# A decoder layer's five engine programs, the same calls interleaved in another sequence

## The chip, the cores and the metric

One core of one Trainium2 chip runs the kernel. The metric is the device time of one execution in microseconds (us), as a median over executions. The core has five engines with a program each: PE (TensorE), ACT (ScalarE), DVE (VectorE), POOL (GpSimd) and SP (SyncE, which here only issues transfers). Each engine runs its own program in the order written, and the programs meet at semaphores.

## The reference

The input x has 32 sequences of 64 tokens with 256 channels, so 2048 tokens in 16 tiles of 128. Three sublayers follow one another, each behind a layer norm and each added to x:

```python
x = x + attn(layernorm(x))    # W_xy; causal conv of width 4; two sigmoid gates;
                              # h = scan(exp(-8*gate_a*softplus(a_param)), x*gate_x*mult)
                              # out = (gelu(y) * h) @ W_resid
x = x + xattn(layernorm(x))   # q against [ctx ; new k], softmax, v, wo
x = x + ffn(layernorm(x))     # 8 experts: (silu(x Wg) * (x Wu)) Wd, summed with routing weights
```

The recurrence and the attention run within a sequence, so tokens of different sequences are independent. The routing weights come from sigmoid(x Wr / temperature) through exponentials, a zone test and a rank; all eight experts are computed for every token.

## The kernel before, in words

**Blocks.** The 16 tiles are cut into five blocks of 2, 4, 4, 4 and 2 tiles (`TILES`, widths 256, 512, 512, 512, 256). A block b passes through stage 1 (the recurrent sublayer), stage 2 (the attention) and stage 3 (layer norm, router, split of x3), and then the experts see it. The expert weights are loaded 14 times (`LOADS`): at first each load serves the blocks that are ready, later all of them. A pair (load, block) is a step n, 40 in all (`STEPS`); a step of a 2-tile block has one part, one of a 4-tile block two.

**Calls.** Each engine's program is a written list of calls of small helpers. Those that the text speaks of, with the line of their instruction:

- PE: `t1`, `t2`, `t3` transpose the normalized tiles (L1022); `xr`, `y` and the experts' `half_of_gate_up(n, u)` and `down(n)` are products in three terms, high and low part (L1009); `k_context`, `v_context`, `k_new`, `v_new`, `fold`, `resid`, `router` are float32 products (L1001); `gates` L1060, `scores` L1139, `probs_transpose` L1146, `attend` L1157. `t1(b)` waits for `x1` of block b-1, since both use the two banks pA. `half_of_gate_up(n)` waits for the hidden product of step n-1 and, on a new load, for `w_lo`; `half_of_gate_up(0)` also waits until block 1's context keys and values have been taken; `down(n)` waits for `h_lo` of step n.
- ACT: `take_t1` L536, `take_t2` L541, `take_t3` L548, `take_xr` L555, `gelu` L564, `sigmoid` L569, `decay_of` L578, `tanh_of` L583, `square` L592, `root` L597, `take_fold` L601, `take_kctx` L607, `take_vctx` L617, `take_knew` L623, `take_vnew` L630, `exponentials` L636 (softmax), `take_tp` L642, `route_tanh` L652, `route_exponentials` L658 and L659, `expert_hi` L665 (rounds the expert weights), `silu` L669, `round_h` L673, `softplus_exp` L677, `round_w_xy` L681. Where the function is not in the active table, a table load stands ahead of the instruction.
- DVE: `ln_statistics` L1464 to L1470, `normalize` L1482, `rest_of_t1` L1488, `conv` L1499 and L1502, `multiplier_squared` L1510, `scan` L1522 and L1525, `gelu_times` L1532, `x1` L1537, `softmax_shift` L1544 and L1549, `softmax_sum` L1555, `x2` L1564, `route_distance` L1570 to L1579, `route_ranks` L1599 to L1609, `route_weights` L1623 to L1635, `gated_up` L1642, `accumulate` L1653, `rest_of_w_xy` L1673, and the one-time chain `softplus_argument` (L1668), `decay_argument`, `decay_series` and `decay_rates` (L1679 to L1701).
- POOL: `inverse_deviation` L334, `input_gate` L341, `round_x3` L346, `rest_of_x3` L352, `expert_lo` L358 (the weights' low parts), `rest_of_h` L364.
- SP: the loads, in a list of their own that the change leaves alone. There is one buffer for the raw expert weights and one for the transposed context, so a load waits for the last reader: `load_expert(n)` for `expert_lo` of load n-1, and

```python
            def load_context(b):
                if b > 0:
                    sp_eng.wait_ge(kctx_done.sem, kctx_done.all(b - 1))
                    sp_eng.wait_ge(vctx_done.sem, vctx_done.all(b - 1))
```

**What sets the order.** Nothing but these written lists. A call that is ready stands behind every call ahead of it on its engine, also behind one that waits. PE's list interleaves the next block's stage 1, the current block's stage 2 and 3 and the expert steps; from step 15 on it is only experts: both halves of step n, then `down(n-1)`.

Of the kernel before, what the change touches and what calls it, by code (L numbers as in the profile page):

```python
# [78 lines left out]
def decoder_kernel(nc, x, ctx_t, w_xy_d, w_att_d, w_stage1, w_router, channel_vecs, w_experts, temperature, out):  # L79
# [10 lines left out]
    with ExitStack() as stack:  # L90
# [233 lines left out]
        def _(pool):  # L324
# [51 lines left out]
            inverse_deviation(0, 1)  # L376
            for c in range(2):
                expert_lo(0, c)
            expert_lo(0, 2)
            inverse_deviation(0, 2)  # L380
            inverse_deviation(1, 0)
# [10 lines left out]
            input_gate(1, 1)  # L392
            rest_of_h(0, 0)
            inverse_deviation(1, 1)
            for c in range(2):
                expert_lo(2, c)
            for c in range(2):
                input_gate(2, c)
            expert_lo(2, 2)
            rest_of_h(1, 0)  # L400
            rest_of_h(2, 0)
            inverse_deviation(0, 3)
# [6 lines left out]
            for c in range(2):  # L409
                rest_of_x3(1, c)  # L410
            rest_of_h(3, 0)
            for c in range(2):
                expert_lo(4, c)
            expert_lo(4, 2)
            inverse_deviation(1, 2)
            for c in range(2):
                rest_of_h(4, c)
            rest_of_h(5, 0)
            for c in range(2):
                input_gate(3, c)  # L420
            inverse_deviation(0, 4)
            inverse_deviation(2, 2)
            for c in range(2):
                rest_of_h(6, c)
            for c in range(2):
                round_x3(2, c)
# [8 lines left out]
            inverse_deviation(2, 3)  # L435
            for c in range(2):
                input_gate(4, c)
            rest_of_h(8, 0)
            for c in range(2):
                rest_of_h(9, c)  # L440
            for c in range(2):
                expert_lo(6, c)
            expert_lo(6, 2)
# [3 lines left out]
            round_x3(3, 0)  # L447
            rest_of_h(11, 0)
            round_x3(3, 1)
            rest_of_x3(3, 0)  # L450
            for c in range(2):
                rest_of_h(12, c)
            rest_of_h(13, 0)
            expert_lo(7, 0)
            rest_of_x3(3, 1)
            rest_of_h(13, 1)
            expert_lo(7, 1)
# [5 lines left out]
            for c in range(2):  # L463
                rest_of_h(14, c)
            expert_lo(7, 2)
            rest_of_h(15, 0)
            rest_of_h(16, 0)
            rest_of_h(17, 0)
            for c in range(2):
                expert_lo(8, c)  # L470
            rest_of_h(17, 1)
            expert_lo(8, 2)
            for c in range(2):
                rest_of_h(18, c)
# [5 lines left out]
            for c in range(2):  # L480
                rest_of_h(22, c)
            for c in range(2):
                rest_of_h(23, c)
            for c in range(2):
                expert_lo(9, c)
            expert_lo(9, 2)
# [21 lines left out]
            for c in range(2):  # L508
                rest_of_h(33, c)
            for c in range(2):  # L510
                rest_of_h(34, c)
            for c in range(2):
                expert_lo(12, c)
# [13 lines left out]
        def _(act):  # L527
# [155 lines left out]
            softplus_exp()  # L683
            round_w_xy(0)
            for c in range(2):
                take_t1(0, c)
            round_w_xy(1)
            for c in range(2):
                take_xr(0, c)
# [3 lines left out]
            for c in range(2):  # L693
                sigmoid(0, 0, c)
# [6 lines left out]
            for c in range(2):  # L701
                square(0, c)
# [4 lines left out]
            take_fold(1)  # L707
# [5 lines left out]
            for c in range(2):  # L713
                take_t2(0, c)
            for c in range(2):
                take_knew(0, c)
            take_xr(1, 1)
            expert_hi(1)
            take_kctx(1, 0)
            exponentials(0)  # L720
            for c in range(2):
                sigmoid(1, 0, c)
            take_kctx(1, 1)
            take_vnew(0, 0)
            take_tp(0)
            for c in range(2):
# [1329 lines left out]
```

## Time and profile before

| | |
|---|---|
| median of 3 executions | 461.89 us (460.23 to 462.13) |
| the profiled execution | 461.94 us |
| its span, first to last instruction | 460.2 us |
| PE busy | 428.8 us, 93% of the span, 2544 matmuls |
| DVE busy | 254.9 us, 55% |
| ACT busy | 242.1 us, 53% |
| POOL busy | 175.2 us, 38% |
| mean granted TensorE clock | 0.985 |
| moved by DMA | 19.85 MB, mean 43 GB/s |

The span is what the trace shows; the execution's own time is 1.7 us longer. Busy PE time includes matmuls at a low clock, and matmul ends are modelled, so "busy" and "at full speed" are two things. The profile's column PEclk tells them apart: 1.00 is the level of 2.4 GHz and 0.50 that of 1.2 GHz.

### The profile page before, as it was taken

The numbers are of one execution on the slowest core, as the hardware profiler recorded it, in microseconds if no ns is written. First come the engines' busy times: TensorE is split into PE (matmuls) and PEld (weight loads), VectorE is DVE, ScalarE is ACT, GpSimd is POOL, SyncE is SP. The second block draws the span as 40 slices with busy tenths as digits, with TensorE's granted clock in tenths as the row PEclk, the third lists the DMA queues.
The fourth block names the chain that finished last, engine by engine and source line by source line (L and its number), as shares of the span: only waits on it lengthen the run. The fifth ranks groups of instructions, "written<-read, shape, count | busy, mean of one in ns | idle before, by whom it ended". The sixth has DMA issues, their size and how long they took to land.

```text
span 460.2 us, 6930 instructions
## 1 busy us (share of the span) xinstructions
PE 428.8 (93%) x2544; PEld 360.1 (78%) x2544; DVE 254.9 (55%) x648; ACT 242.1 (53%) x378; POOL 175.2 (38%) x161
## 2 busy tenths in 40 slices
PE   2967975999999999999999999999999999999996
PEld 1836564867987767977898879889898898988886
DVE  4565846867778476866566656534243243434324
ACT  2582993679745896668933555332342425224331
POOL 1113430444542222342183346352335623625353
PEclk9988997999999999999999999999999999999999
DMA  8512030001300002002010001020001020100502
GB/s 268 190 48 68 1 114 2 0 10 61 115 2 1 1 0 93 1 1 68 2 64 6 1 0 70 1 69 1 0 1 68 1 70 0 70 1 2 182 1 68
DMA packets 8833, 19.85 MB, mean 43 GB/s; under 512 B 992, under 2 KB 5600, under 8 KB 8800
## 3 DMA queue, kind: packets, MB, share of 16 engines
q1 hardware_dynamic: 8224, 18.88, 12.4%
q10 hardware_dynamic: 576, 0.54, 0.4%
q8 instruction: 20, 0.33, 0.3%
q14 instruction: 13, 0.11, 0.1%
HBM read 17.32 MB, written 2.10 MB: 42 GB/s over the span
## 4 chain that ended last, share of the span: by engine, by line
PE 80%; ACT 4%; DVE 2%; issue 1%; POOL 1%; POOLq 0%; DVEq 0%
PE bank L1009 59%; PE bank L1001 14%; PE bank L1060 2%; PE bank L1022 2%; PE bank L1157 1%; PE bank L1139 1%; POOL w_lo L358 1%; ACT vs L617 0%; ACT w_hi L665 0%; DVE x_all L1537 0%; POOLq L90 0%; DVE h_raw L1642 0%; PE bank L1146 0%; ACT L636 0%; ACT L564 0%
## 5 line engine op out<-in xcount | busy, mean ns | idle before, releaser
L364 POOL TENSOR_TENSOR h_lo<-h_raw,h_hi 128x512 fp32r<-128x512 f32 x64 | 81.7, 1288 | 188.5 <-ACT h_hi L673 188.5
L1009 PE MATMUL bank<-x3t_hi,w_hi 128*128 128x512 f32 (+1 forms) x320 | 113.6, 355 | 1.8 <-POOL x3t_lo L352 0.8
L1009 PE MATMUL bank<-x3t_hi,w_lo 128*128 128x512 f32 (+1 forms) x320 | 111.1, 347 | 0.0
L1009 PE MATMUL bank<-x3t_lo,w_hi 128*128 128x512 f32 (+1 forms) x320 | 111.1, 347 | 0.0
L669 ACT ACTIVATE h_raw<-bank 128x512 f32<-128x512 f32 x64 | 38.1, 597 | 118.5 <-PE bank L1009 118.4
L1642 DVE TENSOR_TENSOR h_raw<-bank,h_raw 128x512 f32<-128x512 f32 x64 | 43.8, 688 | 91.5 <-ACT h_raw L669 74.7
L1653 DVE SCALAR_TENSOR_TENSOR x_all<-bank,combine,x_all 128x256 f32<-128x256 f32 x128 | 55.5, 478 | 38.9 <-PE bank L1009 38.3
L1009 PE MATMUL bank<-w_hi,h_hi 128*128 128x256 f32 x256 | 74.0, 289 | 0.1
L1009 PE MATMUL bank<-w_hi,h_lo 128*128 128x256 f32 x256 | 71.5, 279 | 0.0
L1009 PE MATMUL bank<-w_lo,h_hi 128*128 128x256 f32 x256 | 71.5, 279 | 0.0
L1009 PEld LDWEIGHTS bank<-x3t_hi,w_hi 128*128 128x128 f32 x320 | 60.5, 189 | 10.9 <-issue 3.2
L1009 PEld LDWEIGHTS bank<-x3t_hi,w_lo 128*128 128x128 f32 x320 | 60.5, 189 | 7.7
L1009 PEld LDWEIGHTS bank<-x3t_lo,w_hi 128*128 128x128 f32 x320 | 60.5, 189 | 7.2 <-issue 0.5
L358 POOL TENSOR_TENSOR w_lo<-w_raw,w_hi 128x512 fp32r<-128x512 f32 x42 | 53.2, 1289 | 27.6 <-ACT w_hi L665 27.5
L673 ACT ACTIVATE h_hi<-h_raw 128x512 fp32r<-128x512 f32 x64 | 39.6, 628 | 25.5 <-DVE h_raw L1642 25.5
L1009 PEld LDWEIGHTS bank<-w_hi,h_hi 128*128 128x128 f32 x256 | 48.1, 188 | 5.2 <-POOL h_lo L364 2.7
L1009 PEld LDWEIGHTS bank<-w_lo,h_hi 128*128 128x128 f32 x256 | 48.1, 188 | 0.5
L1009 PEld LDWEIGHTS bank<-w_hi,h_lo 128*128 128x128 f32 x256 | 48.1, 188 | 0.0
L1022 PE MATMUL bank<-ident,xn 128*128 128x128 f32 x96 | 14.1, 287 | 9.7 <-DVE xn L1482 7.3
L665 ACT ACTIVATE w_hi<-w_raw 128x1536 fp32r<-128x1536 f32 x14 | 20.7, 1480 | 4.1 <-PE bank L1009 3.4
L334 POOL TENSOR_TENSOR rstd<-var_eps,exponent 128x4 f32<-128x4 f32 (+1 forms) x15 | 13.3, 885 | 24.1 <-DVE var_eps L1470 24.1
L1502 DVE SCALAR_TENSOR_TENSOR xc<-xr_pad,vec,xc 128x512 f32<-128x512 f32 (+1 forms) x30 | 20.8, 695 | 2.8
(130 smaller groups left out, 620.4 us busy)
## 6 DMA issues: line engine op xcount, KB each, us to landing
w_raw<-w_experts SPq DMA_DIRECT2D x14, 768.0 KB, 4.3
out<-x_all SPq DMA_DIRECT2D x8, 256.0 KB, 5.2
x_all<-x SPq DMA_DIRECT2D x1, 1792.0 KB, 11.9
ctx_in<-ctx_t SPq DMA_DIRECT2D x3, 512.0 KB, 4.4
w_raw<-w_xy SPq DMA_DIRECT2D x2, 256.0 KB, 5.5
w<-w_stage ACTq DMA_DIRECT2D x1, 512.0 KB, 5.5
w_att<-w_attention SPq DMA_DIRECT2D x1, 512.0 KB, 6.7
ctx_in<-ctx_t SPq DMA_DIRECT2D x2, 256.0 KB, 5.1
```

The lines of the kernel that those rows point to most:

```text
L334: pool.tensor_tensor(rstd[:, n, 0:TILES[b]], var_eps[:, n, 0:TILES[b]], exponent[:, 0:TILES[b]], ALU.pow).then_inc(ln_rstd[n].sem, 1)
L358: pool.tensor_tensor(w_lo[:, load % 2, at], w_raw[:, at], w_hi[:, load % 2, at].bitcast(F32), ALU.subtract).then_inc(wlo_done.sem, 1)
L364: pool.tensor_tensor(hidden(h_lo, n, f), hidden(h_raw, n, f), hidden(h_hi, n, f).bitcast(F32), ALU.subtract).then_inc(hlo_done.sem, 1)
L665: act.activation(w_hi[:, load % 2, :], w_raw[:], ACT.Copy).then_inc(whi_done.sem, 1)
L669: act.activation(hidden(h_raw, n, f), hidden_bank(n, f, 0), ACT.Silu).then_inc(silu_done.sem, 1)
L673: act.activation(hidden(h_hi, n, f), hidden(h_raw, n, f), ACT.Copy).then_inc(hhi_done.sem, 1)
L1001: last = pe.matmul(dst, lhs(k), rhs(k), start=(k == 0), stop=(k == C - 1))
L1009: last = pe.matmul(dst, p(k), q(k), start=(n == 0), stop=(n == 3 * C - 1))
L1022: last = pe.transpose(dst[c][:, chunk(t)], xn[n][:, t, chunk(c)], ident[:])
L1502: ins = dve.scalar_tensor_tensor(out=view, in0=src, scalar=vec[:, c, i:i + 1], in1=view, op0=ALU.mult, op1=ALU.add)
L1642: dve.tensor_tensor(hidden(h_raw, n, f), hidden_bank(n, f, 1), hidden(h_raw, n, f), ALU.mult)\
L1653: dve.scalar_tensor_tensor(out=x_all[:, at, :], in0=down_bank(n, half)[:, D * (t % 2):D * (t % 2) + D], scalar=combine[:, at, e:e + 1], in ...
```

## The change

No helper, buffer, semaphore, load or instruction is changed, and SP's list stays. The lists of calls of PE, ACT, DVE and POOL are written in another sequence. The core of the diff, by engine, for the places that the text speaks of:

```diff
 POOL
-            for c in range(2):
-                expert_lo(0, c)
+            earlier_experts()
+            expert_lo(0, 0)
+            inverse_deviation(0, 2)
+            expert_lo(0, 1)
             expert_lo(0, 2)
-            inverse_deviation(0, 2)
             inverse_deviation(1, 0)
-            earlier_experts()
-            expert_lo(1, 0)
-            input_gate(1, 0)
-            expert_lo(1, 1)
+            for c in range(2):
+                expert_lo(1, c)
             expert_lo(1, 2)
+            for c in range(2):
+                input_gate(1, c)
 ACT
+            round_w_xy(0)
+            for c in range(2):
+                take_t1(0, c)
             softplus_exp()
-            round_w_xy(0)
-            for c in range(2):
-                take_t1(0, c)
...
+            for c in range(2):
+                sigmoid(1, 0, c)
             expert_hi(1)
-            take_kctx(1, 0)
+            for c in range(2):
+                sigmoid(1, 1, c)
+            decay_of(1, 0)
             exponentials(0)
...
-            take_vctx(1, 0)
+            root(1, 0)
+            for c in range(2):
+                take_kctx(1, c)
+            for c in range(2):
+                take_vctx(1, c)
             for c in range(2):
                 take_t3(0, c)
-            take_vctx(1, 1)
-            for c in range(2):
-                root(1, c)
-            for c in range(2):
-                gelu(1, c)
+            root(1, 1)
+            gelu(1, 0)
+            route_tanh(0)
+            gelu(1, 1)
+            route_exponentials(0)
             silu(0, 0)
-            route_tanh(0)
-            route_exponentials(0)
+            round_h(0, 0)
...
+            take_xr(2, 0)
+            for c in range(2):
+                take_knew(1, c)
+            silu(2, 0)
+            take_xr(2, 1)
+            for c in range(2):
+                sigmoid(2, 0, c)
 PE
-            y(0, 0)
             v_context(0, 0)
-            y(0, 1)
+            for c in range(2):
+                y(0, c)
             for c in range(2):
                 k_context(1, c)
             resid(0, 0)
             t1(1)
+            v_context(1, 0)
             xr(1, 0)
             t2(0)
             xr(1, 1)
             for c in range(2):
                 k_new(0, c)
+            for c in range(2):
+                gates(1, c)
             scores(0)
             v_new(0, 0)
-            gates(1, 0)
-            v_context(1, 0)
             probs_transpose(0)
-            gates(1, 1)
             attend(0)
...
                 resid(1, c)
+            half_of_gate_up(1, 0)
             t1(2)
-            for c in range(2):
-                half_of_gate_up(1, c)
+            half_of_gate_up(1, 1)
             down(0)
...
             t2(2)
+            xr(3, 0)
             for c in range(2):
                 k_new(2, c)
-            for c in range(2):
-                xr(3, c)
+            xr(3, 1)
...
+            router(2)
             t1(4)
             down(6)
-            router(2)
...
+            probs_transpose(4)
             down(12)
-            probs_transpose(4)
             attend(4)
 DVE
+            ln_statistics(0, 0)
+            normalize(0, 0)
+            rest_of_w_xy(0)
+            for c in range(2):
+                rest_of_t1(0, c)
             softplus_argument()
-            ln_statistics(0, 0)
             decay_argument()
...
+            for c in range(2):
+                conv(1, 0, c)
             conv(1, 0, 2)
             conv(1, 0, 3)
-            softmax_shift(0)
             for c in range(2):
                 conv(1, 1, c)
             conv(1, 1, 2)
             conv(1, 1, 3)
+            normalize(0, 2)
             ln_statistics(0, 3)
+            softmax_shift(0)
             softmax_sum(0)
             x2(0, 0)
...
+            accumulate(0, 0)
             softmax_shift(1)
-            accumulate(0, 0)
+            softmax_sum(1)
+            normalize(0, 3)
+            ln_statistics(0, 4)
             accumulate(1, 0)
```

From step 14 on ACT's list changes from `silu`, `silu`, `round_h`, `round_h` of neighbouring steps mixed to both `silu` of a step and then both `round_h`; `expert_hi(9)` comes one to two steps earlier. PE's list is unchanged there.

## Rows read from the trace of the kernel before

**Rows 1.** The page, part 2: PE and its granted clock in 40 slices of the span.

```profile
PE   2967975999999999999999999999999999999996
PEclk9988997999999999999999999999999999999999
```

**Rows 2.** Busy time by stretch: us, busy (instructions) of PE, PEld, DVE, ACT, POOL, PEclk, DMA, GB/s.

```profile
29.50:33.00 3.50, 3.50 (x6) 1.37 (x5) 3.31 (x11) 3.14 (x5) 0.26 (x1) 0.51 0.02 5
39.80:43.20 3.40, 3.40 (x11) 2.71 (x11) 0.40 (x2) 0.67 (x2) 0.00 (x0) 0.50 0.02 9
70.50:77.30 6.80, 4.12 (x10) 3.31 (x11) 5.44 (x18) 2.55 (x6) 0.00 (x0) 0.50 0.01 4
77.30:280.00 202.70, 198.29 (x1199) 162.15 (x1198) 136.52 (x354) 134.74 (x206) 78.75 (x71) 1.00 0.07 24
280.00:450.00 170.00, 170.00 (x1065) 151.29 (x1065) 66.67 (x146) 58.15 (x91) 75.09 (x61) 1.00 0.11 37
```

**Rows 3.** PE's waits over the whole span: us in total, times, longest us.

```profile
PE bank L1001 <- DVE sig L1532: 4.6, 1, 4.6
PE bank L1001 <- DMA ctx_in<-ctx_t: 3.8, 1, 3.8
PE bank L1022 <- DVE x_all L1537: 2.4, 3, 0.8
PE bank L1157 <- ACT probs_t L642: 1.4, 2, 1.1
PE bank L1001 <- ACT x2t L541: 0.7, 1, 0.7
PE bank L1009 <- POOL w_lo L358: 0.5, 1, 0.5
```

**Rows 4.** SP's queue in time: start us, us, and what.

```profile
24.57 0.55 SPq L285 DMA_DIRECT2D ctx_in<-ctx_t  x1
```

**Rows 5.** PE in time: start us, us, and what.

```profile
10.00 0.58 PE L1009 MATMUL bank<-x1t_hi,w_xy_hi 128*128 128x256 f32 x1 [1.53 <-DVE w_xy_lo L1673]
21.80 0.36 PE L1009 MATMUL bank<-x1t_hi,w_xy_hi 128*128 128x256 f32 x1 [0.23 <-ACT sig L569]
22.59 1.89 PE L1001 MATMUL bank<-w_att,ctx_in 128*128 128x256 f32 x8
29.03 5.40 PE L1001 MATMUL bank<-ctx_in,w_att 128*128 128x512 f32 x8 [3.84 <-DMA ctx_in<-ctx_t]
34.27 1.89 PE L1001 MATMUL bank<-w,sig 128*128 128x256 f32 x8
73.18 5.75 PE L1001 MATMUL bank<-w,sig 128*128 128x256 f32 x16 [4.65 <-DVE sig L1532]
```

**Rows 6.** DVE in time: start us, us, and what.

```profile
4.44 0.16 DVE L1668 SCALAR_TENSOR_TENSOR sp<-vec 128x2 f32<-128x2 f32 x1 [4.44 <-DMA temp<-temperature]
31.14 0.42 DVE L1532 TENSOR_TENSOR sig<-sig,gelu_y 128x256 f32<-128x256 f32 x1
36.19 0.69 DVE L1537 TENSOR_TENSOR x_all<-bank,x_all 128x512 f32<-128x512 f32 x1 [2.17 <-PE bank L1001]
48.12 0.42 DVE L1544 TENSOR_REDUCE smax<-bank 128x2 f32<-128x256 f32 x1 [0.64 <-PE bank L1139]
50.44 2.46 DVE L1502 SCALAR_TENSOR_TENSOR xc<-xr_pad,vec,xc 128x512 f32<-128x512 f32 x3
70.39 1.23 DVE L1525 TENSOR_TENSOR_SCAN sig<-a,sig 128x512 f32<-128x512 f32 x1
```

**Rows 7.** ACT in time: start us, us, and what.

```profile
7.06 0.63 ACT L681 ACTIVATE w_xy_hi<-w_raw 128x512 fp32r<-128x512 f32 x1 [2.22 <-DMA w_raw<-w_xy]
...
58.05 1.34 ACT L578 ACTIVATE a<-sig,neg_decay 128x512 f32<-128x512 f32 x2
67.00 1.28 ACT L564 ACT_TABLE_LOAD   x1
71.19 0.27 ACT L652 ACTIVATE inside<-bank,half_inv_temp 128x16 f32<-128x16 f32 x1
```

More of the change, by code:

```diff
@@ L838, in _ @@
             for c in range(2):
-                take_xr(4, c)
-            for c in range(2):
                 silu(7, c)
+            take_xr(4, 0)
+            expert_hi(5)
+            take_xr(4, 1)
             for c in range(2):
@@ L853, in _ @@
                 sigmoid(4, 1, c)
-            for c in range(2):
-                decay_of(4, c)
             expert_hi(6)
+            decay_of(4, 0)
             for c in range(2):
@@ L925, in _ @@
             silu(20, 0)
-            silu(21, 0)
             round_h(20, 0)
-            round_h(21, 0)
-            silu(21, 1)
-            silu(22, 0)
-            round_h(21, 1)
-            silu(22, 1)
+            for c in range(2):
+                silu(21, c)
+            expert_hi(9)
+            for c in range(2):
+                round_h(21, c)
+            for c in range(2):
+                silu(22, c)
             for c in range(2):
@@ L990, in _ @@
             round_h(37, 0)
+            round_h(38, 0)
             silu(38, 1)
-            for c in range(2):
-                round_h(38, c)
+            round_h(38, 1)
             silu(39, 0)
@@ L1304, in _ @@
             gates(3, 0)
-            half_of_gate_up(5, 0)
             v_new(2, 0)
-            half_of_gate_up(5, 1)
-            gates(3, 1)
+            for c in range(2):
+                half_of_gate_up(5, c)
             probs_transpose(2)
             v_new(2, 1)
+            gates(3, 1)
+            attend(2)
             down(5)
             y(3, 0)
-            attend(2)
             for c in range(2):
@@ L1340, in _ @@
             gates(4, 1)
-            k_context(4, 0)
+            for c in range(2):
+                k_context(4, c)
             attend(3)
-            k_context(4, 1)
             v_context(4, 0)
@@ L1737, in _ @@
             normalize(1, 0)
[L1738 to L1740 removed]
+            for c in range(2):
+                conv(1, 0, c)
             conv(1, 0, 2)
             conv(1, 0, 3)
[L1743 removed]
             for c in range(2):
@@ L1785, in _ @@
                 multiplier_squared(2, c)
-            normalize(0, 3)
             accumulate(2, 0)
-            sequence_starts(2, 0)
-            softmax_sum(1)
+            for c in range(2):
+                sequence_starts(2, c)
             for c in range(2):
@@ L1913, in _ @@
             gated_up(15, 0)
-            accumulate(14, 0)
+            for c in range(2):
+                accumulate(14, c)
             route_ranks(4)
@@ L1983, in _ @@
             gated_up(35, 0)
+            gated_up(36, 0)
             accumulate(34, 0)
-            for c in range(2):
-                gated_up(36, c)
+            gated_up(36, 1)
             accumulate(34, 1)
```

420 lines of the change are left out of this document (199 added, 221 removed).

## The prediction

> **What bounds the kernel now.** I read the page's slices first. PE is full from the second quarter on and short of full only in the first fifth of the span and in the last slice; the granted clock dips only in that first fifth [rows 1]. The stretches say the same in numbers: from 280 to 450 us PE is busy 170.00 of 170.00 us, from 77.3 to 280 us 198.29 of 202.70 [rows 2]. So PE's amount of work bounds the kernel, and a new sequence of the same calls can change three things only: PE's idle time before 77.3 us, the 4.4 us of idle time between 77.3 and 280, and the matmuls that run at 0.50 of the clock, in three stretches of 3.5, 3.4 and 6.8 us [rows 2]. All idle time of PE is 460.2 - 428.8 = 31.4 us, the ceiling for a gain by waits. Most of the first slice of 11.5 us and four tenths of the last one (some 4 us) are part of it [rows 1]; the order at the end is unchanged.
>
> Third, the list of PE's waits tells what ended them [rows 3]: 4.6 us for the last product of block 1's recurrence before `resid(1)`, 3.8 for the context of block 1, three of 0.8 for `x1` before a `t1`, 1.1 for the transposed probabilities of block 4, 0.7 for `take_t2(2)`, 0.5 for `w_lo`.
>
> **The change part by part.** The profiled execution took 461.94 us, the median is 461.89, so the sum can be set against either.
>
> A. *The start and the context of block 1.* `softplus_argument` waits for the temperature until 4.44 and has the layer norm behind it on DVE [rows 6]; now the norm goes first and `rest_of_w_xy(0)` stands ahead of `rest_of_t1(0)`. The raw weights arrive as before, at 7.06, and take 0.63 to round [rows 7]; a remainder of 512 columns costs 0.69 like the addition of x1, one of 256 columns 0.42 like the last product of block 0 [rows 6]. With two of the latter that puts the start of `xr(0, 0)` at about 9.35 instead of 10.00 [rows 5], 0.65 earlier. PE is then busy without a real gap up to `v_context(0, 0)`. That call comes ahead of `y(0, 0)`, worth 22.59 - 21.80 = 0.79, and the wait of 0.23 ahead of that `y` falls on it no more [rows 5]. SP issues block 1's context when `v_context(0, 0)` is done, at 24.57 [rows 4]; the sum of the three is 1.67, so it goes at 22.9, and `k_context(1)` starts at 27.4 instead of 29.03. The recurrence of block 0 had its last product at 31.14 + 0.42 = 31.56 [rows 6], while `resid(0)` waited behind `k_context(1)` until 34.27 [rows 5], so this is a gain at x1 of block 0: **1.6 us**. The moved one-time DVE chain (13 small ones, 2.5 us) lands after `conv(0)`, under `gates(0)` and the sigmoids; if that cover went, `decay_of(0)` would come up to 2.5 us late, which the 2.7 us between 31.56 and 34.27 just hold.
>
> B. *The low clock in `k_context(1)`.* Its 8 pieces took 5.40 us; at full clock 8 pieces of half the columns took 1.89 [rows 5], some 0.215 each, so here 0.43 each and 3.44 together. PE had been idle from 25.2 to 29.03, and the clock fell behind that. The idle time shrinks to some 2.9 us. Bounds: nothing, or 1.96. I take **0.8**, between them, since the idle time is shorter but not gone.
>
> C. *From x1 of block 0 to `resid(1)`.* Before: 36.19 to 73.18, 37.0 us [rows 5, 6]. I walk the new lists with the old durations, in the old time scale with x1 at 36.19. `v_context(1, 0)` fills the 1.6 us that PE waited for `x1t_lo`, and the second low stretch (39.8 to 43.2 [rows 2]) should go with that gap. `conv(1)` has lost `normalize(0, 2)` and `softmax_shift(0)` from its midst: it ends at about 48.2 instead of 50.44 + 2.46 = 52.9 [rows 6]. `gates(1)` ends at 49.7, sigmoids at 51.5, and `decay_of(1, 0)` starts at 52.8 instead of 58.05 [rows 7]. Against that the softmax of block 0 is late: `softmax_shift(0)` starts at 51.5 instead of 48.12 [rows 6], behind 3.2 us of `normalize(0, 2)` and `ln_statistics(0, 3)`, and `attend(0)` ends at 56.6, with PE idle some 3.7 us around it. Nothing is gained there: before it ended at the same place. Then x2 at 57.7, `t3(0)` at 61.5, `take_t3(0)` only at 64.7 since all four context takes stand ahead (0.6 and 1.2 us each), `root(1, 1)` 65.3, a table load, `gelu(1, 0)` 67.2, the tanh 67.5. On DVE `gelu_times(1, 0)` ends at 67.9, `route_distance(0)` at 68.9, `scan(1, 1)` (0.7 for the product, 1.23 for the scan [rows 6]) at 70.8, and `resid(1)` starts at 71.5, not 73.18: **1.6 us**. Bounds: nothing (the early decay is spent in the queue), or 2.6, if `route_distance(0)` is not in the way.
>
> D. *`resid(1)` at half clock*: 16 pieces in 5.75 us [rows 5], where 8 of them took 1.89 at full clock and 16 take 3.44. The idle time ahead shrinks from 4.65 to about 2. Bounds nothing and 2.3; I take **1.5**.
>
> E. *Waits that get cover.* `half_of_gate_up(1, 0)` between `resid(1)` and `t1(2)`: 0.8. It is ready if `gated_up(0, 0)` has come, which now stands behind `route_ranks(0)` (2.4 us); by the walk it ends just as `resid(1)` does. `w_lo` of load 2: 0.5, since `half_of_gate_up(2)` now comes after `k_new(1)`. `xr(3, 0)` between `t2(2)` and `k_new(2)`: 0.7. `router(2)` between `resid(3)` and `t1(4)`: 0.8. `probs_transpose(4)` ahead of `down(12)`: 1.1 [rows 3]. Together **3.9**.
>
> F. *New waits.* Walking PE's list up to `attend(2)`, I find no call that must wait, but slacks of only 0.5 to 1.2 us at three places: `down(2)` behind `accumulate(1, 0)`, `t2(2)` behind `normalize(1, 2)`, and `down(5)` behind `take_vnew(2, 1)` and `round_h(5)`. The nearest rows for a short miss are the 0.8 of [rows 3]; three such cost **2.4**. Bounds: nothing, or 7 us if each block's chain slips by as much as a `conv` half (3 us).
>
> G. *After 280 us*: nothing. PE's list is the same there; `down(n-1)` stands behind 5.6 us of the next step's halves, and `silu`, `silu`, `round_h`, `round_h`, `rest_of_h` add up to less (0.6, 0.6, 0.6, 0.6, 1.3). With `expert_hi(9)` (1.5) ahead of `round_h(21)` it is 4.8 against 5.6: the thinnest cover, and 1.5 us if it goes.
>
> The sum is 1.6 + 0.8 + 1.6 + 1.5 + 3.9 - 2.4 = 7.0 us: 461.9 - 7.0 = **454.9 us**, say 455. The best ends give 1.6 + 1.96 + 2.6 + 2.3 + 3.9 = 12.4, or 449.5. With nothing from B, C and D and half of E, 1.6 + 2.0 - 2.4 = 1.2 remain, or 460.7.
>
> **The tables.** A table load is 1.28 us, and the trace has one ahead of a gelu but none between `silu(0)` and the tanh [rows 7]: one set has silu and tanh. No row shows a tanh right behind a gelu, which is what the change writes: gelu, tanh, gelu. The page "ScalarE: Activation LUTs" of the Trainium skill (section "Table sets: the hidden batching unit") says to group activations by set and lists tanh with exp and with sigmoid but not with gelu; by that rule the new order alternates sets. This case's loads neither confirm nor refute it.
>
> **Rivals.**
>
> 1. *The tanh costs two loads.* 2 x 1.28 = 2.6 us more on ACT between `gelu(1, 0)` and `gelu(1, 1)`. Of that 1.3 lie ahead of `route_distance(0)` and so ahead of `scan(1, 1)`; the rest is covered by that scan. 455 + 1.3 = **456.3**.
>
> 2. *Given back.* The blocks' chains on ACT and DVE, not PE, set the pace up to 230 us: PE arrives early and waits. For it: the walk of C already has PE waiting 3.7 us around `attend(0)` for the softmax. Against it: between 77.3 and 280 it is busy 134.74 of 202.70 and DVE 136.52 [rows 2]. New waits of 7 us against 9.4 of gains, less what C overstates: **461**.
>
> 3. *Slower.* One chain: `take_xr(2, 1)` now stands behind `silu(2, 0)`, which waits for `half_of_gate_up(2, 0)`. So half a conv (3.0 us) starts later, then `gates(2, 1)`, the sigmoids, and behind those `exponentials(1)` with its load (1.28); and DVE stands in `softmax_sum(1)`, right behind the shift, with `normalize(0, 3)` and `accumulate(1, 0)` queued, for which `down(2)` waits. In my walk `down(2)` has 1.2 us to spare; it decides from where `half_of_gate_up(2, 0)` ends more than 1.2 us later than the walk has it. Blocks 2, 3 and 4 have like pairs. Three times (3.0 + 1.28) = 12.8 us against 9.4: **465.3**. Against it: the PE work of one block (some 40 us) is longer than that chain.
>
> **How the numbers follow.** Forecast 0.60, its own range 450.5 to 459; tables 0.13; given back 0.17; slower 0.10. A measurement of this kernel can tell about 0.5%, 2.3 us. Faster than 459.6: the first two and a quarter of the third, 0.77. Same: the rest of the third, 0.13. Slower: 0.10. The range from 450.5 leaves out the slower case and the tails: up to 460.7.
>
> **What would show it.** Right: `k_context(1)` near 27.4; `decay_of(1, 0)` some 5 us earlier and `resid(1)` starting near 69; PE idle around `attend(0)` of 3 to 4 us; no wait of a `t1` for `x1` of 0.8; PE full from 280. Low clock in one stretch at most. Wrong: a DMA or DVE wait of over 3 us after 80 us, PE idle after 280, or `resid(1)` still at 73. 43 loads of tables say rival 1, 41 my count; before there were 44.

## The result, and the profile after

The changed kernel takes **448.46 us** (4 executions, 447.31 to 450.58) against 461.75 (460.23 to 462.13): a ratio of 0.973, 95% interval 0.970 to 0.976, 13.3 us less. In a later comparison it was 448.58 against 461.55. The forecast was 455 with a range from 450.5 to 459: the direction was right, the size was half of what came, and the time lies outside the range.

The profiled execution took 450.58 us, with a span of 448.9; it is the slowest of the four. The page of the changed kernel, busy time, PE's slices and its clock:

```profile
PE 424.7 (95%) x2544; PEld 359.9 (80%) x2544; DVE 256.9 (57%) x648; ACT 238.3 (53%) x375; POOL 176.8 (39%) x161
PE   2978779999999999999999999999999999999996
PEclk9969988999999999999999999999999999999999
```

PE's busy time fell by 4.1 us although its matmuls are the same 2544: "busy" holds low clock and, since the ends of matmuls are modelled, short waits. ACT has three instructions fewer, all table loads (44 before, 41 now). PE's waits over the whole span of the changed kernel answer to [rows 3]:

```profile
PE bank L1022 <- DVE xn L1482: 6.9, 1, 6.9
PE bank L1001 <- DMA ctx_in<-ctx_t: 3.3, 1, 3.3
PE bank L1001 <- ACT x3t L548: 2.5, 1, 2.5
PE bank L1009 <- DVE x1t_lo L1488: 1.9, 1, 1.9
PE bank L1060 <- DVE xc L1502: 1.5, 2, 1.0
PE bank L1157 <- ACT probs_t L642: 1.3, 1, 1.3
PE bank L1022 <- DVE x_all L1537: 0.8, 1, 0.8
PE bank L1009 <- ACT vs L617: 0.7, 1, 0.7
```

The 4.6 us for the last product of block 1, two of the three waits for x1, the waits for `x2t` and `w_lo` and the 1.1 for block 4's probabilities are gone. New are 1.5 for `conv(1)` at `gates(1)`, 1.3 for block 0's probabilities (0.3 before) and 0.7 for a context take, and the wait for `x3t` has grown from 1.6 to 2.5. All but the 0.7 lie ahead of 65 us. By stretch (columns as in [rows 2]):

```profile
26.60:33.40 6.80, 6.34 (x8) 2.73 (x9) 3.84 (x13) 3.34 (x6) 3.23 (x3) 0.51 0.00 0
64.00:71.40 7.40, 6.80 (x32) 6.62 (x32) 5.26 (x15) 5.72 (x9) 1.06 (x2) 0.54 0.20 79
77.00:270.40 193.40, 192.50 (x1167) 157.63 (x1167) 135.36 (x343) 130.07 (x201) 77.45 (x69) 1.00 0.08 25
```

Low clock is still there, twice, but PE idles only 0.9 of 193 us in the middle, where it idled 4.4 before. PE in time, answering to [rows 5]:

```profile
9.90 0.55 PE L1009 MATMUL bank<-x1t_hi,w_xy_hi 128*128 128x256 f32 x1 [1.88 <-DVE x1t_lo L1488]
...
20.45 1.89 PE L1001 MATMUL bank<-w_att,ctx_in 128*128 128x256 f32 x8
...
27.05 6.75 PE L1001 MATMUL bank<-ctx_in,w_att 128*128 128x512 f32 x8 [3.29 <-DMA ctx_in<-ctx_t]
33.65 1.89 PE L1001 MATMUL bank<-w,sig 128*128 128x256 f32 x8
...
70.42 3.80 PE L1001 MATMUL bank<-w,sig 128*128 128x256 f32 x16
```

`v_context(0, 0)` ends at 22.0, SP issues the context at 22.44 (22.9 forecast), and `k_context(1)` starts 2.0 us earlier. It then loses 1.35 of them, since nearly all of it runs at the low clock. `resid(1)` starts at 70.42 without a wait and ends at 74.2 instead of 78.9: the last product of block 1 was ready at 69.97, and PE came 0.45 later, since `half_of_gate_up(0)` ran at the low clock. ACT answers to [rows 7] with the early decay, and with a tanh between two gelus that has no table load on either side:

```profile
51.74 0.72 ACT L578 ACTIVATE a<-sig,neg_decay 128x512 f32<-128x512 f32 x1
...
65.00 0.60 ACT L564 ACTIVATE gelu_y<-bank 128x512 f32<-128x512 f32 x1
65.49 0.27 ACT L652 ACTIVATE inside<-bank,half_inv_temp 128x16 f32<-128x16 f32 x1
65.65 0.60 ACT L564 ACTIVATE gelu_y<-bank 128x512 f32<-128x512 f32 x1
```

**Where the time went**, by three marks that both traces have: the end of `resid(1)`, the start of `router(4)`, the end of the span.

| us | to the end of resid(1) | to router(4) | to the end | span |
|---|---|---|---|---|
| before | 78.9 | 200.1 | 181.2 | 460.2 |
| after | 74.2 | 195.3 | 179.4 | 448.9 |
| difference | -4.7 | -4.8 | -1.8 | -11.3 |

The other 2 us of the median are in executions that have less low clock than the profiled one (0.992 and 0.996 against 0.985).

### The profile page after: what moved, and what is told of

Same layout as the page of the kernel before. It is cut to its first block, busy times and chain, and to the rows that moved or that the text cites. A ratio compares the mean times of both kernels' runs of the same rounds, so it can differ in the third digit from the quotient of the medians.

```text
span 448.9 us, 6927 instructions
## 1 busy us (share of the span) xinstructions
PE 424.7 (95%) x2544; PEld 359.9 (80%) x2544; DVE 256.9 (57%) x648; ACT 238.3 (53%) x375; POOL 176.8 (39%) x161
## 4 chain that ended last, share of the span: by engine, by line
PE 89%; ACT 3%; DMA 2%; DVE 2%; issue 2%; POOLq 0%; SPq 0%; DVEq 0%; ACTq 0%
PE bank L1009 64%; PE bank L1001 17%; PE bank L1060 3%; PE bank L1022 2%; PE bank L1139 1%; PE bank L1157 1%; DMA w_raw<-w_xy 1%; DMA ctx_in<-ctx_t 1%; DVE xc L1502 1%; ACT vs L617 1%; PE bank L1146 0%; ACT a L578 0%; POOLq L90 0%; ACT L578 0%; ACT tnh L583 0%
## 5 line engine op out<-in xcount | busy, mean ns | idle before, releaser
L364 POOL TENSOR_TENSOR h_lo<-h_raw,h_hi 128x512 fp32r<-128x512 f32 x64 | 82.7, 1304 | 180.8 <-ACT h_hi L673 180.8
L1642 DVE TENSOR_TENSOR h_raw<-bank,h_raw 128x512 f32<-128x512 f32 x64 | 43.8, 688 | 94.8 <-ACT h_raw L669 78.9
L1009 PE MATMUL bank<-w_hi,h_hi 128*128 128x256 f32 x256 | 73.0, 285 | 0.1
L1653 DVE SCALAR_TENSOR_TENSOR x_all<-bank,combine,x_all 128x256 f32<-128x256 f32 x128 | 55.5, 478 | 30.5 <-PE bank L1009 30.2
L1009 PEld LDWEIGHTS bank<-x3t_hi,w_hi 128*128 128x128 f32 x320 | 61.6, 192 | 10.3 <-issue 3.5
L1009 PEld LDWEIGHTS bank<-x3t_hi,w_lo 128*128 128x128 f32 x320 | 61.7, 193 | 7.7
L1009 PEld LDWEIGHTS bank<-x3t_lo,w_hi 128*128 128x128 f32 x320 | 61.6, 193 | 6.9 <-issue 0.2
L358 POOL TENSOR_TENSOR w_lo<-w_raw,w_hi 128x512 fp32r<-128x512 f32 x42 | 53.6, 1299 | 32.7 <-ACT w_hi L665 32.7
L1502 DVE SCALAR_TENSOR_TENSOR xc<-xr_pad,vec,xc 128x512 f32<-128x512 f32 (+1 forms) x30 | 22.4, 745 | 2.9
L334 POOL TENSOR_TENSOR rstd<-var_eps,exponent 128x4 f32<-128x4 f32 (+1 forms) x15 | 13.3, 887 | 23.3 <-DVE var_eps L1470 23.1
L1001 PE MATMUL bank<-ctx_in,w_att 128*128 128x512 f32 (+1 forms) x40 | 18.7, 617 | 3.3 <-DMA ctx_in<-ctx_t 3.3
```

Source lines behind the costliest of these rows:

```text
L334: pool.tensor_tensor(rstd[:, n, 0:TILES[b]], var_eps[:, n, 0:TILES[b]], exponent[:, 0:TILES[b]], ALU.pow).then_inc(ln_rstd[n].sem, 1)
L358: pool.tensor_tensor(w_lo[:, load % 2, at], w_raw[:, at], w_hi[:, load % 2, at].bitcast(F32), ALU.subtract).then_inc(wlo_done.sem, 1)
L364: pool.tensor_tensor(hidden(h_lo, n, f), hidden(h_raw, n, f), hidden(h_hi, n, f).bitcast(F32), ALU.subtract).then_inc(hlo_done.sem, 1)
L1001: last = pe.matmul(dst, lhs(k), rhs(k), start=(k == 0), stop=(k == C - 1))
L1009: last = pe.matmul(dst, p(k), q(k), start=(n == 0), stop=(n == 3 * C - 1))
L1502: ins = dve.scalar_tensor_tensor(out=view, in0=src, scalar=vec[:, c, i:i + 1], in1=view, op0=ALU.mult, op1=ALU.add)
```

## The experiments

**The lists cut in three.** Each engine's list was cut where old and new have made the same calls: behind `resid(1, 1)`, `round_h(0, 0)`, `x1(1, 1)` and `input_gate(1, 1)`, and around the last routing. `e1_front` takes the new part ahead of the first cut, `e2_middle` the one between them, `e3_tail` the last one, each with the rest old.

```diff
 # e2_middle, PE as an example: the old list up to the cut, then the new one
             for c in range(2):
                 resid(1, c)
+            half_of_gate_up(1, 0)
             t1(2)
-            for c in range(2):
-                half_of_gate_up(1, c)
+            half_of_gate_up(1, 1)
...
```

> The new sequence only up to the end of resid(1), round_h(0), x1(1) and input_gate(1); the old lists behind that. Theory (the gain is three separate parts, front, middle and tail, each a sum of waits of PE): the traces put the end of resid(1) at 78.9 before and at 74.2 after, so 4.7 us less than before, about 457, plus up to 2 us where an execution has less of the low clock. Rival (the sequences only work as a whole, the old middle cannot take the earlier start): under 2 us.

> The new sequence only in the middle, from t1(2) up to probs_transpose(4) and the routing of block 4; old front and tail. Theory: 4.8 us less than before (279.95 - 78.9 = 201.05 against 270.43 - 74.2 = 196.23), about 457. Rival (the middle gains only because the front delivers earlier): under 2 us.

> The new sequence only from step 14 on. Theory: weight loads of down waited 2.4 us for h_lo before and 0.3 after, so 1.8 to 2.1 us less, about 459.8. Rival (my prediction's step G, nothing after 280 us): within 0.5 us of before.

Measured against 461.10: front **455.26** (ratio 0.986, 0.984 to 0.989), middle **458.16** (0.994, 0.991 to 0.997), tail **459.08** (0.995, 0.993 to 0.997). So 5.8, 2.9 and 2.0 us; together 10.8 of the 13. Front and tail came as the theories had them. The middle gave neither the 4.8 of the theory nor the rival's "under 2". Alone it has a wait that the whole does not have:

```profile
PE bank L1009 <- POOL h_lo L364: 1.3, 1, 1.3
```

Its stretch from `resid(1)` to `router(4)` is 197.9 us, and all of its 2.6 us over the 195.3 of the changed kernel lie ahead of `scores(1)`: `h_lo` comes 1.3 us late behind the old front, and `take_t2(1)` 0.8 late. From there on both take the same time within 0.1. So the three parts are separate gains, but for this seam.

**The tail, ACT alone.** `e4_tail_act` is the kernel before with ACT's new list from step 16 on: the grouping in the manner of the lines below, and with it the earlier `expert_hi(9)`.

```diff
             silu(28, 0)
-            silu(29, 0)
             round_h(28, 0)
-            round_h(29, 0)
-            silu(29, 1)
+            for c in range(2):
+                silu(29, c)
+            for c in range(2):
+                round_h(29, c)
```

> The old lists but for ACT's from step 16 on (both silu of a step, then both round_h). Theory: the tail's gain is this grouping alone, so the same time as the run with the whole new tail, about 459.8, and the waits for h_lo fall from 2.4 to about 0.3 us. Rival (the earlier expert_lo(9) or DVE's interleave do it): within 0.5 us of before, waits for h_lo near 2.4.

Measured: **460.03** (0.997, 0.995 to 0.999), 1.1 us of the tail's 2.0. The waits of the weight loads between 280 us and the last `down`, first of the kernel before, then of the changed one:

```profile
PEld bank L1009 <- POOL h_lo L364: 2.4, 7, 0.4
PEld bank L1009 <- issue: 1.8, 5, 0.4
```

```profile
PEld bank L1009 <- POOL h_lo L364: 0.3, 1, 0.3
PEld bank L1009 <- issue: 0.3, 1, 0.3
```

In the kernel before the weight load of twelve `down` pauses for some 0.35 us; the profile puts seven of these down to `h_lo` and five to no releaser. Part of each pause is covered by the matmul in flight: from the start of the last matmul ahead of such a `down` to the start of its second matmul it is 0.54 us with a pause and 0.35 without, so a pause costs PE 0.2 us. Eleven of the twelve are gone in the changed kernel, 2 us in all, as the tail gains. Ahead of the `down` at 302.4 us `round_h` stood behind a `silu` of the next step, which itself waited 2.36 us for PE:

```profile
299.84 0.60 ACT L669 ACTIVATE h_raw<-bank 128x512 f32<-128x512 f32 x1 [2.36 <-PE bank L1009]
300.33 0.62 ACT L673 ACTIVATE h_hi<-h_raw 128x512 fp32r<-128x512 f32 x1
```

With ACT's list alone ten of the twelve are gone, the five without a releaser among them, and one is left as it was. But the `down` at 302.1 us waits 0.88 instead of 0.35: in POOL's old list its `rest_of_h` stands behind two parts of `expert_lo`. From `router(4)` to the last matmul it takes 176.5 us, against 177.7 before and 175.8 with the whole tail. The theory held for the larger part, not for all.

**PE's covers without the suppliers.** `e5_cover` makes on PE the five moves of term E, all other lists old; `e7_cover_four` leaves `xr(3, 0)` where it was.

```diff
+            half_of_gate_up(1, 0)
             t1(2)
...
+            xr(3, 0)
             for c in range(2):
                 k_new(2, c)
...
+            router(2)
             t1(4)
             down(6)
-            router(2)
...
+            probs_transpose(4)
             down(12)
-            probs_transpose(4)
```

> The old lists of ACT, DVE and POOL; on PE alone five calls are moved as in the change: half_of_gate_up(1, 0) ahead of t1(2), half_of_gate_up(2, 0) behind k_new(1), xr(3, 0) behind t2(2), router(2) ahead of t1(4), probs_transpose(4) ahead of down(12). Theory (my term E: five waits get cover): 3.9 us less than before, about 457.9, if each call is ready where it now stands. Rival (the other engines' old lists deliver them late, so that the waits come back at the moved calls): under 1.5 us.

> The old lists; on PE four of the five moves, without xr(3, 0) behind t2(2). In the run with all five PE waited 2.5 us more for x1t_lo at xr(3, 0) and 2.4 for the probabilities of block 2, since the other engines' old lists deliver block 3 late. Theory (that one move made the run slower, the other four gain what I gave them, less the h_lo waits they cause): 1 to 3 us less than before. Rival (each of the moves fails without the new lists of the other engines): not faster than before.

Measured: **468.16** against 461.37 (1.014, 1.010 to 1.018) and **464.59** against 460.42 (1.010, 1.007 to 1.013). Both theories of mine fell and both rivals stood: not faster by 3.9 but slower by 6.8, and with four moves still slower by 4.2. PE's waits of the run with four moves, from 80 to 300 us, and a stretch of it (columns as in [rows 2]):

```profile
PE bank L1146 <- ACT probs L636: 2.4, 1, 2.4
PE bank L1001 <- ACT x2t L541: 1.6, 2, 0.9
PE bank L1009 <- POOL h_lo L364: 1.3, 1, 1.3
...
267.80:271.20 3.40, 3.40 (x18) 3.40 (x17) 0.33 (x2) 3.10 (x5) 1.40 (x2) 0.50 0.00 0
```

`probs_transpose(4)` ahead of `down(12)` waits 2.4 us for exponentials that the old ACT list has behind `silu(13, 1)`; `scores(4)` to `router(4)` takes 22.7 us instead of 19.7. Of these 3.0 us the wait explains 1.3, since PE waited 1.1 there before; behind it comes a stretch at 0.50 of the clock that the kernel before does not have, worth up to 1.7. The two moves of gate halves cost 1.1 (21.5 instead of 20.4 from `resid(1)` to `scores(1)`). `router(2)` is the only one that gains, 0.3. `xr(3, 0)` costs 4.0 more in the other run (207.9 us from `resid(1)` to `router(4)`, not 203.9), where a second new low stretch follows its wait of 2.5 us (142.6 to 146.0 us). So a good part of the loss is low clock that the new waits bring with them: the two of the ten executions of `e5_cover` with the clock of the kernel before (0.984) took 463.8 and 464.1 us, 2.4 and 2.7 more than the kernel before, and those at 0.977 and 0.978 took 469.4 to 470.3.

**The suppliers without PE.** `e9_old_pe_middle` is the changed kernel with PE's list old from `t1(2)` to `attend(4)`; `e10_undo_transpose` undoes one move.

```diff
 # e10_undo_transpose, on the changed kernel
-            probs_transpose(4)
             down(12)
+            probs_transpose(4)
             attend(4)
```

> The changed kernel with the old list of PE in the middle, from t1(2) to attend(4); ACT, DVE and POOL stay new. Theory (the covers work only where PE's list and the suppliers' lists move together, as the run with PE's moves alone showed): the suppliers' new lists without PE's are no gain either, so at least the 4.8 us of the middle are lost, 453.5 or more. Rival (the suppliers' lists carry the middle's gain and PE's moves are worth only their own waits): 3.9 us or less are lost, 452.5 at most.

> The changed kernel with probs_transpose(4) back behind down(12), all else new. On the old lists this move made things worse by 2.9 us between scores(4) and router(4) (22.7 instead of 19.8). Theory (it gains its wait only because ACT now has the exponentials ahead of silu(13)): undone it costs 1.1 us, 449.7. Rival (ACT's new list alone removes the wait): no change.

Measured: **472.31** (against 460.89: 1.025, 1.023 to 1.028), 24 us more than the changed kernel, and **449.84**. Some of PE's waits of the first:

```profile
PE bank L1009 <- POOL h_lo L364: 3.6, 2, 3.5
...
PE bank L1139 <- ACT kk L623: 3.0, 1, 3.0
```

and of the second, where the changed kernel has 1.3 in this row:

```profile
PE bank L1157 <- ACT probs_t L642: 1.9, 2, 1.3
```

The first theory held, and by far more than its bound. `e9_old_pe_middle` has the new front and tail with their gains; its middle takes 218.5 us, 23.2 more than in the changed kernel and 18.4 more than before. These 23.2 can be taken apart: PE waits 17.8 us there where the changed kernel waits 0.7, fourteen times, each with some 0.2 that its row does not show (see E below), and two stretches of 3.4 us at half clock (from 148.6 and 169.1) cost up to 3.4. So neither the five moves of PE nor the suppliers' new lists gain anything alone in the middle; both together gain 4.8. PE's whole new list, which moves more calls there than these five, was not tried on the old lists of the others.

The single move is worth less than the 1.1 expected: the new wait for block 4's probabilities is 0.6 us (1.9 less block 0's 1.3), and `scores(4)` to `router(4)` takes 19.2 us instead of 18.6. The medians, 449.84 and the 448.58 of the changed kernel on another chip, are 1.3 apart, but `e10_undo_transpose` saves 11.1 us and the changed kernel 13.0 against the kernel before on their own chips, so they scatter by more than the effect. The suppliers' new lists alone remove half of the wait, which neither theory nor rival had.

**Start of the context.** `e6_context_first` is the kernel before with `v_context(0, 0)` ahead of `y(0, 0)`.

> The old lists, only v_context(0, 0) moved ahead of y(0, 0) on PE. Theory (my term A: the transfer of block 1's context starts by 0.8 us earlier, and k_context(1) with it, since PE waits for it): k_context(1) starts near 28.2 and the end comes 0.8 us earlier, 461. Rival (the low clock falls on other matmuls and decides more than the start): the start moves by 0.8, the end by another amount or in the other direction.

Measured: **459.41** against 461.37 (0.997, 0.993 to 1.000), 2.0 us with an interval from nothing to 3. `k_context(1)` starts at 28.27 (28.2 expected), and PE's wait for the context is 3.1 instead of 3.8. That the end gains more than the start is what the rival said, and it is not settled: the executions of this run have clocks from 0.981 to 0.996, those of the kernel before 0.983 to 0.988, and their times scatter by 2.8 us.

**Block 1's part of the front.** `e8_block1` has the old lists up to `t1(1)`, the new ones up to the first cut.

> The new sequence only from t1(1) to resid(1), that is for block 1; block 0 and everything behind resid(1) as before. The whole front gave 5.8 us. Theory (block 0's part, the context and its clock, and block 1's part add up, 1.5 to 2 and 3.5 to 4 us): 3.5 to 4 us less than before, about 457.5. Rival (block 1's part needs block 0's earlier chains): under 2 us.

Measured: **457.52** against 460.42 (0.994, 0.991 to 0.996), 2.9 us with an interval from 1.7 to 4.0, a little less than I had it, and the rival's "under 2" is not quite excluded. What is left of the front's 5.8 would be block 0's part; that is a remainder, and no run has block 0's part alone.

**The clock.** Filler matmuls whose results are overwritten keep PE busy while it waits; nothing else changes. (The profile shows each of these float32 matmuls as two instructions.) On the changed kernel:

```diff
+            warm(7, w_q, kctx_taken, kctx_taken.at(0, 2), pF[2][:, 0:D])
             for c in range(2):
                 k_context(1, c)
...
+            warm(5, w_q, kctx_taken, kctx_taken.at(1, 2), pF[2][:, 0:D])
             router(0)
```

> The changed kernel again, on the same chip as the runs with filler matmuls: 448.5, between 446.5 and 451, and the executions' times should fall with their granted clock (0.985 to 0.996).

> The changed kernel with 7 filler matmuls (128x256, float32, into a bank that k_context(1) overwrites) ahead of k_context(1), so that PE is not idle while it waits for the context of block 1. Theory (the low clock follows PE's idle stretch, and the 6.75 us of k_context(1) are its price): k_context(1) takes 3.4 us, all granted clocks of 26 to 34 us at 1.00, and the end comes 2 to 3 us earlier than in the changed kernel in executions of equal clock elsewhere. Rival (the low stretch comes at fixed times of the execution, or the next engines are the bound): the same time.

> As the run before, and 5 more fillers between t3(0) and router(0), where PE waits 2.5 us for take_t3. Theory: no low clock at half_of_gate_up(0) either, whose 24 matmuls then take 2.9 instead of 5.2 us; resid(1) is then bound by the last product of block 1, at 69.97 in that trace against 70.42, so only 0.5 us and the part of resid(1) at low clock (0.36) are gained: under 1 us beyond the run before. Rival: the whole 2.3 us.

Measured in one comparison: changed **448.58**, with the first filler **447.56**, with both **447.57**. All four executions of the changed kernel had the clock 0.992, so whether their times fall with it was not answered. The stretch of `k_context(1)` with the first filler:

```profile
26.60:33.40 6.80, 5.80 (x19) 3.22 (x19) 4.81 (x15) 3.25 (x6) 3.33 (x3) 1.00 0.00 0
60.00:67.40 7.40, 6.43 (x32) 6.39 (x33) 4.27 (x12) 6.79 (x11) 2.10 (x4) 0.57 0.36 144
```

`k_context(1)` takes 3.70 us at 1.00, and `resid(0)` starts at 30.5 where it stood at 32.7 in this comparison's changed kernel. The low clock, then, follows PE's idleness and not the time since the start. But the end gains only 1.0 and not 2 to 3, as the next stretch, around `half_of_gate_up(0)`, runs at 0.57. With both fillers the trace has no low clock up to 443 us, and nothing more is gained: `resid(1)` then waits 1.8 us for DVE, as the theory had it ("under 1 us").

The same in the old order, fillers ahead of `k_context(1)`, `xr(1, 0)` and `resid(1)`:

```diff
+            warm(8, kctx_taken.sem, kctx_taken.at(0, 2), pF[2])
             for c in range(2):
                 k_context(1, c)
             resid(0, 0)
             t1(1)
+            warm(3, s_folded, 2, pF[1])
             xr(1, 0)
...
+            warm(10, kctx_taken.sem, kctx_taken.at(1, 2), pF[2])
             for c in range(2):
                 resid(1, c)
```

> The kernel before with filler matmuls in three of PE's idle stretches: 8 ahead of k_context(1), 3 ahead of xr(1, 0), 10 ahead of resid(1); the order is old. Theory (the low clock is the old kernel's loss, too, in the front, and the front's end varies by 4.8 us between executions with the place of the low stretches): all granted clocks at 1.00, resid(1) ends near 74.5 and not at 78.9, the time is near 457.5, and its spread is under 1.5 us. So some 3 to 4 us of the 13 could be had without a new order. Rival (the low clock is a symptom and costs nothing on the critical path): 461.

Measured: **457.27** against 460.89 (0.992, 0.990 to 0.995), its four executions within 0.5 us. Three stretches of it; the first and the last are at 1.00 around where [rows 2] have 0.51 and 0.50:

```profile
26.00:34.00 8.00, 7.65 (x27) 4.67 (x25) 6.62 (x19) 6.30 (x10) 1.55 (x2) 1.00 0.20 55
...
62.60:66.00 3.40, 3.40 (x19) 3.40 (x18) 2.55 (x5) 3.35 (x6) 0.36 (x1) 0.51 0.12 46
...
72.00:79.00 7.00, 6.22 (x44) 5.52 (x43) 4.46 (x15) 3.31 (x5) 1.43 (x2) 1.00 0.00 1
```

So 3.6 us of the old kernel's time goes with its low clock, without a new order. `resid(1)` ends at 74.2. The fillers are not free, and not all granted clocks are 1.00 as the theory had it: `half_of_gate_up(0)` runs at 0.51, the ten fillers start late behind it and are still running when the last product of block 1 is ready, so that `resid(1)` starts 1.06 us behind that product, and 0.06 in the kernel before:

```profile
69.28 1.46 PE L1227 MATMUL bank<-w_att 128*128 128x256 f32 x6
70.57 0.59 PE L1001 MATMUL bank<-w,sig 128*128 128x256 f32 x2
...
68.82 0.68 DVE L1540 TENSOR_TENSOR sig<-sig,gelu_y 128x512 f32<-128x512 f32 x1
```

The low clock of the old order is therefore worth 3.6 us or up to 1.0 more. The spread between traces of kernels with the same old front (`resid(1)` ends at 74.1 in the tail's run, at 78.9 before) is mostly this, too: 2.0 us are `resid(1)` at half clock, 1.6 follow from the low stretch at 39.8, which the tail's run does not have, and 1.2 were there by x1 of block 0, where `k_context(0)` took 2.3 us in one and 3.5 in the other.

**The slow start.** `w3_start` adds to both fillers 17 matmuls ahead of `t1(0)` and 6 ahead of `xr(0, 0)`; `w4_start_only` has only these.

```diff
+            warm_start(17)
             t1(0)
+            warm_start(6)
             xr(0, 0)
```

> As the run before, and 17 fillers (128x128) from 1.6 us on ahead of t1(0) and 6 ahead of xr(0, 0). Before 16 us the matmuls of 256 columns took 0.21 us each, later 0.12, though the column of the granted clock shows 1.00 in both. Theory (PE starts slow and speeds up after it has been busy for a while): xr(0, 0) takes 0.7 instead of 1.45 us, and about 1 us is gained at the context transfer and at the end. Rival (the slow start is not due to idleness): no change in xr(0, 0).

> The changed kernel with only the fillers ahead of t1(0) and xr(0, 0). In the run with all fillers the start of k_context(1) moved by 1.0 us and the end by 1.0. Theory: the same 1.0 us here, 447.6, as these gains lie ahead of all others on the same chain. Rival (the context's low clock takes it back): 448.5.

Measured: all fillers **446.59** (against 461.55: 0.969, 0.967 to 0.971), the fastest kernel of this study, 1.0 us faster than with both others; the start alone **448.18** on another chip (0.973), 0.4 us from the changed kernel's 448.58 and so not told apart from it. The theory's 447.6 is not borne out; the rival's 448.5 is nearer. PE at the start with all fillers:

```profile
1.62 5.51 PE L1232 MATMUL bank<-ident 128*128 128x128 f32 x34 [1.62 <-POOL ident L328]
6.97 0.78 PE L1022 MATMUL bank<-ident,xn 128*128 128x128 f32 x4
7.58 1.50 PE L1232 MATMUL bank<-ident 128*128 128x128 f32 x12
9.41 0.36 PE L1009 MATMUL bank<-x1t_hi,w_xy_hi 128*128 128x256 f32 x1 [0.33 <-DVE x1t_lo L1502]
10.20 1.03 PE L1001 MATMUL bank<-ctx_in,w_att 128*128 128x256 f32 x4
```

`xr(0, 0)` takes 0.79 us, from 9.41 to 10.20, where it took 1.42, from 9.90 to 11.32.

## Why the prediction had the direction and not the size

Two steps of the sum failed, both behind the front. G put the time after 280 us at nothing and it gave 1.9. E - F put the middle at 1.5 and it gave 4.8: F charged 2.4 for waits that did not come, and E counted for each wait only the idle time in its row. Together that is 5.2 of the 6.3 us that were missing; most of the rest is low clock (B and D).

The nearest that the runs come to both orders without low clock is the old one filled (span 455.5) against the new one with both fillers (445.4), by the three marks.

| us | to the end of resid(1) | to router(4) | to the end |
|---|---|---|---|
| old order, filled | 74.2 | 200.0 | 181.3 |
| new order, both fillers | 70.8 | 195.2 | 179.4 |
| measured gain | 3.4, of which 1.0 is the fillers' | 4.8 | 1.9 |
| my terms | A + C = 3.2 | E - F = 1.5 | G = 0 |

The medians of the two are 9.7 us apart (457.27 - 447.57, on two chips), or 10.4 if each is taken against the kernel before on its own chip (3.6 and 14.0 saved). Less the 1.0 us by which the old order's fillers hold `resid(1)` up, the order is worth some 9 us, and the other 4 of the 13 are low clock, from which the old order suffers more.

- **A held**, on the mean. `k_context(1)` starts at 27.05 in the profiled execution (27.4 forecast), and over the traces of this study it starts 1.7 us earlier with the new front (27.15 in seven) than with the old one (28.82 in eight), the 1.67 of the sum. In the pair of profiled executions the 2.0 us came in another way than the walk had it, and that is luck: `xr(0, 0)` started 0.10 earlier and not 0.65, and 1.0 us came from the first matmuls, whose half pace ended near 13 us and not near 16.
- **C came out right as a sum of two things.** From x1 of block 0 to the last product of block 1 it takes 35.35 us in the traces of the old order without a low stretch near 40 us, 36.7 to 37.0 in those with one, and 34.4 in the new order (34.6 to 34.7 with the context's filler). So the order gives 0.7 to 0.95, and the low stretch that goes with the gap, which C had counted in, 1.5. In the profiled pair `resid(1)` starts 2.1 us sooner behind x1, 1.6 forecast. The decay starts at 51.74 (52.8 less the 0.6 us by which x1 came earlier here). PE idles 1.3 us at `attend(0)` and 1.5 ahead of `gates(1)`, where the walk had 3.7 around `attend(0)`.
- **B and D**, 2.3 us for the clock. In the profiled execution B was a loss of 1.35, not a gain of 0.8, and D gained 1.95; two stretches had low clock, and my sign had said one at most. Over the medians the clock gave some 4 us, the 1.5 of C among them. Which matmuls are hit changes from one execution to the next: the kind of term was right, and a single trace cannot give its size.
- **F failed.** It took 2.4 us back for new waits at three places of thin slack. None of the three came: PE's only new wait behind 65 us is the 0.7 for `take_vctx`. A slack found by the walk, however thin, is a wait of nothing, and I charged it like a wait.
- **E was too small** by 1.6 (4.8 + 0.7 against 3.9), though all five waits went. A wait of PE costs more than its row says, since the idle time is counted from the modelled end of the matmul ahead. Before, the last matmul of `resid(1)` and the first transpose of `t1(2)` start 1.17 us apart, with 0.79 shown as idle; in the changed kernel `t1(2)` starts 0.12 behind the matmul ahead of it:

```profile
78.55 0.38 PE L1001 MATMUL bank<-w,sig 128*128 128x256 f32 x1
79.72 0.33 PE L1022 MATMUL bank<-ident,xn 128*128 128x128 f32 x1 [0.79 <-DVE x_all L1537]
...
75.36 0.29 PE L1009 MATMUL bank<-x3t_hi,w_lo 128*128 128x256 f32 x1
75.48 0.27 PE L1022 MATMUL bank<-ident,xn 128*128 128x128 f32 x1
```

So this wait cost 1.05 and not 0.79. In the same way each of the four stretches from one block's `resid` to the next, the last one up to `router(4)`, is shorter by 0.3 to 0.4 more than the rows of its waits explain, 1.3 in all. The other 0.3 of the 1.6 is a wait for `gated_up` that was not in my list. No run isolates a single wait.
- **G failed.** I looked at PE's waits and at its busy 170.00 of 170.00 us and called the tail full. The waits were in the weight loads, in a row of the page that I had not weighed:

```profile
L1009 PEld LDWEIGHTS bank<-w_hi,h_hi 128*128 128x128 f32 x256 | 48.1, 188 | 5.2 <-POOL h_lo L364 2.7
```

Twelve pauses of 0.35 us, each 0.2 for PE, went unseen behind modelled ends of matmuls. My sum of the durations of `silu`, `round_h` and `rest_of_h`, 3.7 against a cover of 5.6 us, left out that a `silu` in between waits for PE's next half, and the `round_h` behind it waits along.

The rivals: two table loads for the tanh did not come (no load, 41 in all). The page "ScalarE: Activation LUTs" of the Trainium skill (section "Table sets: the hidden batching unit") names tanh in the rows of exp and of sigmoid and not in that of gelu; in this trace a tanh stands between two gelus without a load, and the trace decides. "Given back" and "slower" did not happen in the kernel, but the slower rival's mechanism, a supplier that comes late for a call moved ahead on PE, is what made `e5_cover` and `e7_cover_four` slower, with the low clock behind the new waits. In `e9_old_pe_middle`, too, PE waits for suppliers whose order does not fit its own.

## What to carry to other kernels

Where PE is full, look for the rest of the time in its weight loads and its clock, not only in its waits: "busy 100%" hid 2 us, the clock some 4. Count a wait of PE from start to start of its matmuls, here 0.2 to 0.3 us more than the idle time shown. A move that gives a wait cover gains only if the suppliers deliver in time for it; in this kernel moves on one engine alone lost, in part because low clock followed some of the new waits. A low clock that follows an idle wait can be bought off with filler matmuls into a bank that is free anyway, here 3.6 us in the old order and 2.0 in the new (1.0 ahead of `k_context(1)`, nothing more ahead of `router(0)`, 1.0 at the start). Fillers that are still running when the awaited product comes cost time themselves, here up to 1.0 us.

## What the runs showed that I had not expected

- The first matmuls run at half pace while the column of the granted clock says 1.00: 0.21 us for 256 columns until about 13 us in the changed kernel and until 16 in the kernel before, 0.12 later. After 5 us of fillers `t1(0)` and all that follows run at the full pace.
- The same kernel's front ends up to 4.8 us apart in two traces, by the place of the low clock and the end of the slow start, while most executions agree within 0.5% at the end.
- Five moves of PE's new list with the suppliers' old ones do not merely gain nothing, they cost 1.4% (four of them 1.0%). The suppliers' new lists under PE's old one make the middle 18.4 us longer than before, and the kernel 2.5% slower although its front and tail are new.
